# A depthwise convolution between two maps: filler removed, one semaphore per map, taps and shift in another order

### What is the reference?

```python
# one image per core, C = 96, 16 x 16 tokens
x = x + conv_block(ln(x))      # coarse and windowed attention, then:
    # xn = dwconv3x3(repeat(xo), dwx_w, dwx_b)
    # z  = 0.5*xn + 0.5*yo
    # z  = dwconv3x3(z, dw_w, dw_b)      <- the nine taps of this case
    # z  = einsum('bchw,oc->bohw', z, pw_w) + pw_b
t = tokens(x)
t = t + moe(ln(t))             # 4 experts, top 2, exact GELU, 96 -> 384 -> 96
```

### What does the change do?

The filler matmul between the bias matmul (L822) and the first tap is gone. z_done becomes two semaphores, one for each map. TensorE waits for map 0 alone and does two taps of chunk 0 that read only map 0; then it waits for map 1, and ahead of the fifth step for the shifted map. ScalarE shifts the map first and then does its tap, which is now tap 7 of chunk 0 (before: of chunk 1). VectorE does tap 7 and tap 5 of chunk 1 first, on map 1, the one it has copied itself; each of its steps on chunk 0 waits for map 0 too.

```diff
--- before.py
+++ after.py
@@ -48,12 +48,13 @@
 
 
 PE_TAPS = [4, 1, 3, 6, 0]
-PE_STEPS = [(1, 4), (0, 1), (1, 1), (0, 4), (0, 3), (0, 6), (0, 0), (1, 6), (0, None), (1, 3), (1, 0), (1, None)]
-DVE_STEPS = [(0, 7), (0, 5), (0, 2), (1, 5), (0, 8), (1, 8), (1, 2)]
-ACT_STEP = (1, 7)
-
-
-WARM_START, WARM_RSTD, WARM_TURN, WARM_HEAD, WARM_MAP, WARM_NORM, WARM_NORM_LAST, WARM_ROUND = 9, 1, 1, 1, 1, 5, 2, 1
+PE_STEPS = [(0, 4), (0, 1), (1, 4), (1, 1), (0, 3), (0, 0), (0, 6), (1, 6), (0, None), (1, 3), (1, 0), (1, None)]
+ALONE, SHIFTED = 2, 4
+DVE_STEPS = [(1, 7), (1, 5), (0, 5), (0, 2), (0, 8), (1, 8), (1, 2)]
+ACT_STEP = (0, 7)
+
+
+WARM_START, WARM_RSTD, WARM_TURN, WARM_HEAD, WARM_NORM, WARM_NORM_LAST, WARM_ROUND = 9, 1, 1, 1, 5, 2, 1
 TAPS_A = P // NWIN
 TAPS_B = NTAP - TAPS_A
 LN1_EPS, LN2_EPS = 1e-6, 1e-5
@@ -216,7 +217,8 @@
         a_psum, a_max = sem("a_psum"), sem("a_max")
         half_lowered, b_psum, exp_done = [sem(n) for n in ("half_lowered", "b_psum", "exp_done")]
         pv_psum, pv_copied_first, pv_copied, pvT_psum, den_done, fine_done = [sem(n) for n in ("pv_psum", "pv_copied_first", "pv_copied", "pvT_psum", "den_done", "fine_done")]
-        z_psum, z_done, z_shifted, pw_psum = [sem(n) for n in ("z_psum", "z_done", "z_shifted", "pw_psum")]
+        z_psum, z_shifted, pw_psum = [sem(n) for n in ("z_psum", "z_shifted", "pw_psum")]
+        z_done = [sem(f"z_done_{c}") for c in range(CHUNKS)]
         pw_mean_done, pw_centred, x_centred = [sem(n) for n in ("pw_mean_done", "pw_centred", "x_centred")]
         conv_step = [sem(f"conv_step_{c}") for c in range(CHUNKS)]
         pw_column, x_columns, mean2_done, x2_done, eps2_done, rstd2_done, xn2_done = [
@@ -387,18 +389,17 @@
 
             act.wait_ge(z_psum, 1)
             act.wait_ge(z_zero, 2)
-            nc.scalar.activation(z_mid[:, 1:1 + CROWS, :], bank(ZMAP[0])[0:C, 0:P].rearrange("c (i j) -> c i j", j=SIDE), ACT.Copy).then_inc(z_done, 1)
+            nc.scalar.activation(z_mid[:, 1:1 + CROWS, :], bank(ZMAP[0])[0:C, 0:P].rearrange("c (i j) -> c i j", j=SIDE), ACT.Copy).then_inc(z_done[0], 1)
+
+            act.wait_ge(z_done[0], 1)
+            act.wait_ge(z_done[1], 1)
+            nc.scalar.activation(z_left[:, 1:1 + SIDE, 1:SIDE], z_mid[:, 1:1 + SIDE, 0:SIDE - 1], ACT.Copy).then_inc(z_shifted, 1)
 
             c, k = ACT_STEP
             first = z_mid[:, k // 3 + CROWS * c:k // 3 + CROWS * c + CROWS, :]
             act.wait_ge(small_in, 16)
-            act.wait_ge(z_done, CHUNKS)
             nc.scalar.activation(z_acc[:, CROWS * c:CROWS * c + CROWS, :], first, ACT.Identity,
                                  scale=small_sb[0:C, S_DW + k:S_DW + k + 1]).then_inc(conv_step[c], 1)
-
-            act.wait_ge(z_done, CHUNKS)
-            nc.scalar.activation(z_left[:, 1:1 + SIDE, 1:SIDE], z_mid[:, 1:1 + SIDE, 0:SIDE - 1], ACT.Copy).then_inc(z_shifted, 1)
-
 
             nc.scalar.activation(table[:, :], nc.const_aps.tensor(1.0, (P, 1), F32), ACT.Gelu)
             for c in range(CHUNKS):
@@ -528,10 +529,10 @@
 
             dve.wait_ge(z_psum, CHUNKS)
             dve.wait_ge(z_zero, 2)
-            nc.vector.tensor_copy(z_mid[:, 1 + CROWS:1 + SIDE, :], bank(ZMAP[1])[0:C, 0:P].rearrange("c (i j) -> c i j", j=SIDE)).then_inc(z_done, 1)
-
-            dve.wait_ge(z_done, CHUNKS)
+            nc.vector.tensor_copy(z_mid[:, 1 + CROWS:1 + SIDE, :], bank(ZMAP[1])[0:C, 0:P].rearrange("c (i j) -> c i j", j=SIDE)).then_inc(z_done[1], 1)
+
             dve.wait_ge(small_in, 16)
+            dve.wait_ge(z_done[1], 1)
             done = [int(c == ACT_STEP[0]) for c in range(CHUNKS)]
             for c, k in DVE_STEPS:
                 i, j = TAPS[k]
@@ -542,6 +543,8 @@
                 if done[c] == 0:
                     ins = nc.vector.tensor_scalar(dst, src, w, None, ALU.mult)
                 else:
+                    if c == 0:
+                        dve.wait_ge(z_done[0], 1)
                     dve.wait_ge(conv_step[c], done[c])
                     ins = nc.vector.scalar_tensor_tensor(out=dst, in0=src, scalar=w, in1=dst, op0=ALU.mult, op1=ALU.add)
                 ins.then_inc(conv_step[c], 1)
@@ -820,15 +823,10 @@
             pe.wait_ge(pw_column, 1)
             for c in range(CHUNKS):
                 nc.tensor.matmul(bank(CONV[c])[:, 0:COLS], small_sb[:, S_DWB:S_DWB + P], pw_mid[:, :], start=False, stop=False)
-            keep_warm(WARM_MAP, WARM_LATER)
-
-            pe.wait_ge(z_done, CHUNKS)
             pe.wait_ge(taps_ready, len(PE_TAPS))
 
             def convolve(c, k):
                 i, j = TAPS[k]
-                if j == 0:
-                    pe.wait_ge(z_shifted, 1)
                 src = (z_left if j == 0 else z_mid)[:, i + CROWS * c:i + CROWS * c + CROWS, :]
                 nc.tensor.matmul(bank(CONV[c])[:, 0:COLS], src.rearrange("c i j -> c (i j)"), tap_w[:, PE_TAPS.index(k), :], start=False, stop=False)
 
@@ -838,7 +836,12 @@
                 nc.tensor.matmul(bank(CONV[c])[:, 0:COLS], z_acc[:, CROWS * c:CROWS * c + CROWS, :].rearrange("c i j -> c (i j)"), pw_mid[0:C, :],
                                  start=False, stop=True).then_inc(pw_psum, 1)
 
-            for c, k in PE_STEPS:
+            pe.wait_ge(z_done[0], 1)
+            for n, (c, k) in enumerate(PE_STEPS):
+                if n == ALONE:
+                    pe.wait_ge(z_done[1], 1)
+                if n == SHIFTED:
+                    pe.wait_ge(z_shifted, 1)
                 if k is None:
                     pointwise(c)
                 else:
```

### Where does the old version spend its time?

One profiled execution on the slowest core, in us unless ns is written; L12 is line 12 of the kernel. 1 busy time (PEld: TensorE's weight loads), 2 busy tenths in 40 slices (PEclk: granted clock), 3 DMA queues, 4 the chain that ended last, 5 costly groups with the idle time before them and its releaser, 6 DMA issues.

```text
span 40.0 us, 894 instructions; the slowest of 8 cores (39.6 to 40.0 us)
## 1 busy us (share of the span) xinstructions
PE 36.6 (91%) x305; PEld 29.1 (73%) x305; DVE 25.1 (63%) x98; ACT 20.9 (52%) x55; POOL 18.7 (47%) x37
## 2 busy tenths in 40 slices
PE   1999999999998999999999999999999999999600
PEld 1333379997775997764499899647999999999400
DVE  0868686488959999640362795187501789996600
ACT  0297026378977099949220699434683454343000
POOL 3996770694899549999970000740088000000000
PEclk9999999999999999999999999999999999999999
DMA  0160696968998730000000000000000000000021
GB/s 0 28 161 0 142 80 193 272 168 275 286 169 197 235 122 17 8 0 0 0 0 0 0 0 8 0 0 0 16 0 0 0 0 0 0 0 0 0 62 37
DMA packets 1828, 2.47 MB, mean 62 GB/s; under 512 B 720, under 2 KB 1584, under 8 KB 1824
## 3 DMA queue, kind: packets, MB, share of 16 engines
q1 hardware_dynamic: 1616, 2.34, 26.0%
q10 hardware_dynamic: 208, 0.09, 0.8%
HBM read 2.33 MB, written 0.10 MB: 61 GB/s over the span
## 4 chain that ended last, share of the span: by engine, by line
PE 92%; DVE 1%; issue 1%
PE ps L637 16%; PE ps L876 13%; PE ps L725 7%; PE ps L833 6%; PE ps L747 5%; PE ps L864 4%; PE ps L665 4%; PE ps L714 4%; PE ps L865 4%; PE ps L867 4%; PE ps L672 3%; PE ps L738 3%; PE ps L805 2%; PE ps L755 1%; PE ps L650 1%; PE ps L674 1%
## 5 line engine op out<-in xcount | busy, mean ns | idle before, releaser
L637 PE MATMUL ps<-const-bfloat16-1.0 128*128 128x512 bf16 (+1 forms) x20 | 7.2, 496 | 0.8 <-PEq L989 0.8
L876 PE MATMUL ps<-w_sb,hid 128*128 128x96 f32 x48 | 6.6, 269 | 0.0
L417 ACT ACTIVATE hid<-ps 128x256 f32<-128x256 f32 x12 | 4.5, 384 | 3.7 <-PE ps L867 3.7
L876 PEld LDWEIGHTS ps<-w_sb,hid 128*128 128x128 f32 x48 | 6.1, 191 | 0.0
L357 ACT ACTIVATE probs<-ps 128x512 f32<-128x512 f32 (+1 forms) x10 | 4.5, 513 | 1.5 <-PE ps L738 1.5
L637 PEld LDWEIGHTS ps<-const-bfloat16-1.0 128*128 128x128 bf16 x20 | 2.5, 128 | 3.5 <-issue 2.7
L501 DVE TENSOR_REDUCE row_max<-ps 128x4 fp32r<-128x1024 f32 x4 | 4.6, 1216 | 0.4 <-PE ps L714 0.4
L864 PE MATMUL ps<-t_hi,w_hi 97*128 97x256 f32 x12 | 4.2, 353 | 0.0
L314 POOL TENSOR_TENSOR w_lo<-w_sb,w_hi 97x384 fp32r<-97x384 f32 x4 | 4.0, 1006 | 0.3
L725 PE MATMUL ps<-neg_ident,row_max 64*128 64x128 f32 x32 | 3.4, 289 | 0.2
L865 PE MATMUL ps<-t_hi,w_lo 97*128 97x256 f32 x12 | 3.3, 281 | 0.0
(11 more groups left out here) (163 smaller groups left out, 81.0 us busy)
## 6 DMA issues: line engine op xcount, KB each, us to landing
w_sb<-in_w SPq DMA_DIRECT2D x1, 672.0 KB, 8.7
w_sb<-in_w SPq DMA_DIRECT2D x1, 576.0 KB, 9.4
upc_sb<-in_upc SPq DMA_DIRECT2D x1, 248.0 KB, 3.9
b_sb<-in_b SPq DMA_DIRECT2D x1, 192.0 KB, 9.5
choose_b<-in_choose SPq DMA_DIRECT2D x1, 112.0 KB, 3.4
ind_b<-in_ind SPq DMA_DIRECT2D x1, 104.0 KB, 1.9
small_sb<-in_small SPq DMA_DIRECT2D x1, 103.7 KB, 3.2
out<-acc SPq DMA_DIRECT2D x2, 48.0 KB, 1.5
```

The costliest lines, as they stand in the source:

```text
L417: nc.scalar.activation(hid[:, n, :], bank(UP[n % len(UP)])[:, 0:TOK], ACT.Gelu).then_inc(hid_done, 1)
L637: nc.tensor.matmul(bank(k)[:, 0:blocks * P], ones(P), ones(blocks * P), start=True, stop=True)
L876: ins = nc.tensor.matmul(bank(Y[e][c])[:, C * c:C * c + C], hid[:, n, P * c:P * c + P], w2_sb[:, n, :], start=(j == 0 and (c == 0 or Y[e][ ...
```

### How fast was the old version?

| | |
|---|---|
| time before, median of 3 runs | 41.7 us (41.65 to 41.85) |
| the profiled execution's own time | 41.7 us |
| its span, slowest core (6) | 40.0 us (the cores: 39.6 to 40.0) |
| granted TensorE clock, core 6 | 1.000 |
| busy over the span: PE, DVE, ACT, POOL | 91%, 63%, 52%, 47% |
| PE busy in 22 to 25 us | 3.00 us of 3.00 |
| ScalarE's table load for Gelu (L403) | from 23.21 us, 1.28 us long |
| idle of VectorE before the first normalising (L554), on GpSimd's power | 1.23 us |

### What was predicted before the run?

Chunk 0's accumulator and the table activation were taken to bound the squares. -0.22 us on TensorE, +0.25 us new wait and +0.05 us extra waits and longer shift gave about +0.08 us: 41.70 becomes 41.78 us, range 41.58 to 42.03.

### What happened to the run time?

Slower: a run takes 0.72% more time than it did.

The changed kernel is slower: its ratio to the kernel before is 1.0072, 95% interval 1.0043 to 1.0102. It took 41.98, 42.08 and 42.09 us, the kernel before 41.65 to 41.85 us. Executions in which one or more cores need about 8 us more (48.6 us instead of 40) occur with either kernel and are left out of these times and of every ratio. The profile of the changed kernel is read from core 1, which has a span of 40.3 us at a granted clock of 1.000.

The account below looks back on a forecast made before the run.

Parts of the forecast that it names:

- TensorE's freed time would become a wait: TensorE ahead of chunk 0's pointwise matmul: the 0.22 us freed by dropping the filler turns into waiting for the accumulator.
- the third VectorE step waits for ScalarE's tap behind the shift: VectorE's tap 5 of chunk 0: due at 23.07, starts at about 23.27, as ScalarE's tap ends near 23.21.
- The size of the wait: Chunk 0's accumulator: VectorE steps 0.31 us apart fill it near 24.22 instead of 24.02; TensorE waits some 0.25 us.
- the 0.25 us of new wait: TensorE at chunk 0's pointwise matmul: it could start near 24.10 but follows the accumulator near 24.38; counted as +0.25 us.
- the 0.05 us for extra waits and a longer shift: VectorE's added waits and ScalarE's longer shift: together +0.05 us in the sum at the squares.
- the table load keeps the squares from starting earlier: Squares of chunk 0 at 24.75, behind the table activation ending at 24.71: this floor stays even with an earlier matmul.
- the filler's removal frees 0.22 us: TensorE's queue ahead of the taps, said to be never idle: dropping the filler matmul gives -0.22 us.

### Why was the prediction wrong?

The prediction was a time of 41.78 us against 41.70 before, between 41.58 and 42.03, with a chance of 0.61 on a change within 0.5% and 0.28 on slower. The changed kernel took 1.0072 of the time before (1.0043 to 1.0102) and 42.08 us in the middle, just above the range (the ratio times 41.70 gives 42.00, just inside it). A loss of 0.08 us was forecast and 0.30 us were measured: the direction and the wait that decides were right, the size of that wait was not.

Times below are often given as a distance behind the copy, that is behind the start of VectorE's copy of map 1, which is at 22.12 us before and at 22.09 us after on the cores that were read.

**The main cause of the measured outcome** is that VectorE and ScalarE fill the accumulator of chunk 0 later than before, by 0.55 us (2.41 us behind the copy instead of 1.86), and TensorE's pointwise matmul and all that follows wait for it. With only the VectorE and ScalarE part of the change the kernel took 1.0089 of the time before, and the squares of chunk 0 started 2.96 us behind the copy, as in the whole change. With TensorE's part and the earlier shift, but the old taps on VectorE and ScalarE, it took 0.9954, and the squares came 2.50 us behind it (2.63 before). So a gain of 0.19 us by the ratio was there, and it was swallowed whole. Of the 0.55 us, 0.21 went when the two waits of each VectorE step on chunk 0 were swapped, and 0.14 more when ScalarE's tap was also put ahead of its shift; of the 0.20 us left, 0.08 are at VectorE's first step, whose wait for map 1 also stands second in the source, and the rest goes with the new order of the steps.

**That TensorE's freed time would become a wait: right.** The first tap matmul moved from 0.44 to 0.22 us behind the copy, and the weight load of the pointwise matmul then waited 0.43 us for the accumulator.

**That the third VectorE step waits for ScalarE's tap behind the shift: right, and well placed.** It was forecast at about 23.27, 1.15 us behind the copy, and came 1.18 behind it (23.27 on a core whose copy began at 22.09). With the two waits of each VectorE step swapped in the source, putting ScalarE's tap ahead of the shift brought that step forward by 0.13 us, and the ratio went from 1.0043 to 1.0012.

**The size of the wait: the step that failed.** The failed terms are the 0.25 us of new wait and the 0.05 us for extra waits and a longer shift. The prediction spaced VectorE's steps by 0.31 us, the mean of six steps in one row, and had the accumulator full 2.10 us behind the copy. It was full at 2.41. Of the 0.31 us missed, 0.27 lie between the third and the fifth step:

- 0.12 us: the mean mixed two spacings. In the kernel before the six steps, seen one by one on core 6, start at 22.76, 23.13, 23.39, 23.65, 23.90 and 24.27:

```profile
22.76 0.34 DVE L546 SCALAR_TENSOR_TENSOR z_acc<-z_mid,small_sb,z_acc 96x120 f32<-96x120 f32 x1
23.13 0.34 DVE L546 SCALAR_TENSOR_TENSOR z_acc<-z_mid,small_sb,z_acc 96x120 f32<-96x120 f32 x1
23.39 0.33 DVE L546 SCALAR_TENSOR_TENSOR z_acc<-z_mid,small_sb,z_acc 96x120 f32<-96x120 f32 x1
23.65 0.33 DVE L546 SCALAR_TENSOR_TENSOR z_acc<-z_mid,small_sb,z_acc 96x120 f32<-96x120 f32 x1
23.90 0.33 DVE L546 SCALAR_TENSOR_TENSOR z_acc<-z_mid,small_sb,z_acc 96x120 f32<-96x120 f32 x1
24.27 0.34 DVE L546 SCALAR_TENSOR_TENSOR z_acc<-z_mid,small_sb,z_acc 96x120 f32<-96x120 f32 x1
```

Where a step adds to what the step just ahead of it wrote, it starts 0.37 us later; where the two are on different chunks, 0.26. The old order put a step of chunk 1 between two of chunk 0; the new order has the last three of chunk 0 in a row, with 0.37 at best for both. The Trainium skill, "VectorE: DVE Perf Modes", section "The DRAIN you can't avoid", says that the next operation does not start until the pipeline is empty, but that one "that is not held starts earlier". The trace agrees: a step that waits for the result of the one ahead, 0.34 us long, starts 0.37 us behind its start, and one that needs nothing from it starts after 0.26, before it has ended. The same section says that in a chain of copies a semaphore behind each cost nothing extra. For these steps the trace differs, as waiting for the step just ahead costs 0.11 us, and the measurement decides.
- 0.15 us: the steps were 0.44 us apart, not 0.37. Each step on chunk 0 has two waits, and the one that came true last, for the accumulator's count, ran as an instruction of its own on VectorE's queue ahead of the step, with 0.09 us from the end of the result to the start of the step instead of 0.03. With the order of the two waits swapped and nothing else changed, the spacing was 0.37 us, the accumulator 0.21 us earlier (the third step gained as well) and the ratio 1.0043. The Trainium skill, "Perfetto Trace Analysis", section "Identifying Dependency Chains", says that an instruction that waits on several engines may get separate event instructions ahead of it for the additional waits; the trace agrees, with 0.07 us for each where that one comes true last.

Three smaller things in the sum nearly cancel. The wait that was set at 0.25 us is 0.28 by the prediction's own times (24.38 less 24.10). The pointwise matmul was put 0.15 us behind the full accumulator and came 0.05 behind it (24.50 to 24.55). The squares were left at their old distance of 0.43 us behind the start of that matmul and came 0.50 behind it.

**That the table load keeps the squares from starting earlier: wrong.** The prediction had the squares start behind the end of the table activation, because they stood 0.04 us behind it before. With the old taps on VectorE and ScalarE and only TensorE's part of the change they started 0.09 us before that activation ended, 0.11 us behind its start, so the floor lay 0.13 us lower than it was taken to be (24.62 instead of 24.75). In the kernel before the squares had been released by the pointwise matmul, which ended at the same moment. The Trainium skill, "ScalarE: Activation LUTs", section "What ACT_TABLE_LOAD costs", says that back-to-back activations overlap by about 93 ns; these two overlap by 0.09 us. With the table load moved on top of that into ScalarE's idle time, ahead of its copy of map 0, the squares came only 0.04 us earlier still and the ratio did not move (0.9962 against 0.9954). This error did not add to the missed time, since the accumulator was later than either; it made the change look as if it had nothing to win.

**That the filler's removal frees 0.22 us: true only together with the new order.** With the filler alone taken out, the first tap's weights still loaded 0.34 us behind the copy and the squares came 2.63 us behind it, as before: the filler stood in the wait for both maps.

### What carries over to other kernels?

Do not space a chain of dependent steps by the mean of a row that holds dependent and independent ones: read the start of each step, then count how many steps in a row build on one another. Where one instruction needs two waits, put the one that comes true last where it is part of the instruction (here: first in the source); the other order cost 0.07 us at each step of this chain. And before an engine's gain is counted, look at when its first instruction that needs another engine's result will get it: the part that reordered TensorE won 0.5% without the new taps of the other engines, and nothing with them.

### What did the runs show of the hardware?

- VectorE's multiply-add of 96x120 f32 takes 0.34 us, but the next one starts 0.26 us behind it when it needs nothing from it, and 0.37 us behind it when it waits for it.
- A wait that stands as its own instruction on VectorE's queue and comes true last puts 0.09 us between the release and the step (23.18 to 23.27); as part of the instruction it is 0.03 us (23.20 to 23.23). Where the one that stands alone had come true before, the steps were 0.37 us apart, as with a single wait.
- A weight load of TensorE that had been held by the accumulator starts 0.04 to 0.05 us behind the step that filled it; the squares follow that load by 0.50 to 0.51 us in every kernel in which they waited for the pointwise matmul.
